# A recurrent cell on one core: the argument of one chunk's tanh in SBUF in place of PSUM

**Profiler page.** One profiled execution on the slowest core, in us unless ns is written; L12 is line 12 of the kernel. 1 busy time (PEld: TensorE's weight loads), 2 busy tenths in 40 slices (PEclk: granted clock), 3 DMA queues, 4 the chain that ended last, 5 costly groups with the idle time before them and its releaser, 6 DMA issues.

```text
span 2229.1 us, 157400 instructions
## 1 busy us (share of the span) xinstructions
PE 2054.1 (92%) x62504; PEld 1947.3 (87%) x62504; DVE 2050.8 (92%) x17923; ACT 1267.0 (57%) x8721; POOL 334.6 (15%) x785
## 2 busy tenths in 40 slices
PE   8999999999999999999999999999999999999997
PEld 8888888888888888888888888888888888888886
DVE  8999999999999999999999999999999999999998
ACT  5555555555555555555555555555555555555554
POOL 3111111111111111111111111111111111111110
PEclk9999999999999999999999999999999999999995
DMA  1000000000000000000000000000000000000000
GB/s 55 24 23 14 23 19 19 23 14 23 24 14 23 16 22 24 14 23 23 14 23 14 23 24 14 24 22 15 23 14 24 23 14 23 14 23 24 14 18 13
DMA packets 20748, 45.74 MB, mean 21 GB/s; under 512 B 2608, under 2 KB 2608, under 8 KB 20016
## 3 DMA queue, kind: packets, MB, share of 16 engines
q1 hardware_dynamic: 19584, 35.66, 4.9%
q10 hardware_dynamic: 432, 0.02, 0.0%
HBM read 18.89 MB, written 16.78 MB: 16 GB/s over the span
## 4 chain that ended last, share of the span: by engine, by line
DVE 47%; PE 39%; ACT 8%; issue 6%; DMA 0%; POOLq 0%; DVEq 0%
PE set_bank L314 38%; DVE aux_bank L509 20%; DVE aux_bank L499 15%; ACT aux_bank L384 8%; DVE aux_s L509 4%; DVE hist L446 4%; DVE hist L452 3%; PE in_bank L268 1%; PE set_bank L277 0%; DVE xpart L441 0%; DMA wz_whole<-wz_dram 0%; DVE wh_rest L429 0%; DVE wz_rest L429 0%; DVE zpart L475 0%; DVE wz_part L434 0%
## 5 line engine op out<-in xcount | busy, mean ns | idle before, releaser
L314 PE MATMUL set_bank<-hist,wh_part 128*128 128x24 bf16 x49152 | 1404.1, 173 | 154.7 <-DVE hist L452 151.8
L314 PEld LDWEIGHTS set_bank<-hist,wh_part 128*128 128x128 bf16 x49152 | 1305.5, 96 | 252.1 <-DVE hist L452 251.6
L384 ACT ACTIVATE aux_bank<-aux_bank 128x8 f32<-128x8 f32 x3072 | 497.8, 162 | 898.4 <-DVE aux_bank L499 898.4
L499 DVE TENSOR_REDUCE aux_bank<-set_bank 128x8 f32<-128x24 f32 x3072 | 587.8, 191 | 166.6 <-PE set_bank L314 138.2
L268 PE MATMUL in_bank<-xpart,wz_part 128*128 128x128 bf16 x9072 | 671.1, 217 | 0.2 <-issue 0.2
L452 DVE TENSOR_TENSOR hist<-hist 128x8 f32<-128x8 f32 x4092 | 613.2, 162 | 0.0
L509 DVE TENSOR_TENSOR_SCAN aux_bank<-aux_bank,zu 128x16 f32<-128x16 f32 x3072 | 595.6, 194 | 2.6 <-issue 2.2
L446 DVE TENSOR_TENSOR hist<-hist 128x8 f32<-128x8 f32 x4092 | 574.8, 161 | 0.0
L390 ACT ACTIVATE hist<-aux_bank 128x8 f32<-128x8 f32 x3072 | 540.9, 176 | 52.2 <-DVE aux_bank L509 2.5
L268 PEld LDWEIGHTS in_bank<-xpart,wz_part 128*128 128x128 bf16 x9072 | 517.4, 96 | 0.4 <-issue 0.4
L223 POOL TENSOR_TENSOR zpart<-zpart 128x128 f32<-128x128 f32 x504 | 201.8, 400 | 867.0 <-DVE zu L456 445.8
(11 more groups left out here) (31 smaller groups left out, 65.4 us busy)
## 6 DMA issues: line engine op xcount, KB each, us to landing
xpart<-x_dram SPq DMA_DIRECT2D x64, 256.0 KB, 3.2
y_dram<-ybuf SPq DMA_DIRECT2D x64, 256.0 KB, 2.1
wz_whole<-wz_dram SPq DMA_DIRECT2D x4, 256.0 KB, 4.5
wh_whole<-wh_dram SPq DMA_DIRECT2D x4, 256.0 KB, 5.8
alpha_s<-alpha_dram ACTq DMA_DIRECT2D x1, 2.0 KB, 3.1
hist<-h_dram ACTq DMA_DIRECT2D x1, 16.0 KB, 3.8
bias_s<-bias_dram ACTq DMA_DIRECT2D x1, 2.0 KB, 4.5
```

What stands on the lines that cost most here:

```text
L314: mm = pe.matmul(part_sets(j), w_block("h", w, j, k), upper(hist[:, before, :, cols(k)]), start=False, stop=(i == FINAL[j]), skip_group_ch ...
L384: nc.scalar.activation(gate_pairs(j)[:, 1::2], aux[j][:, SUM_AT:SUM_AT + B], ACT.Sigmoid)\
L499: dve.tensor_reduce(aux[j][:, SUM_AT:SUM_AT + B], part_sets(j).rearrange("p a c -> p c a"), AX.X, ALU.add).then_inc(pre_sum[j], 1)
```

**Timings so far.**

| | before |
|---|---|
| median of 3 runs | 2232.57 us (2231.11 to 2233.02) |
| the profiled execution, time | 2231.01 us |
| its span | 2229.1 us |
| PE busy | 2054.1 us (92%) |
| DVE busy | 2050.8 us (92%) |
| ACT busy | 1267.0 us (57%) |
| POOL busy | 334.6 us (15%) |
| chain that ended last | DVE 47%, PE 39%, ACT 8%, issue 6% |

**Computes.**

```python
def step(h, z_t):
    gate = sigmoid(h @ Wh.T + z_t @ Wz.T + b)
    h_new = tanh(h * leak + gate * z_t)      # leak = 1 - alpha
    return h_new, h_new
y = x + scan(step, h0, x)                    # every z_t is x at step t
```

**Modification.** The scan of chunk 3 writes its pairs to a new SBUF tile of 128x16 float32, and the tanh of chunk 3 reads them there. The gates and the sum of chunk 3 stay in its PSUM bank; the other chunks are as they were.

```diff
         aux_s = sb("aux_s", [P, AUX_COLS], fp32)
+        arg_s = sb("arg_s", [P, 2 * B], fp32)
...
         def arg_pairs(j):
-            return aux[j][:, ARG_AT:ARG_AT + 2 * B]
+            return arg_s[:, :] if j == CH - 1 else aux[j][:, ARG_AT:ARG_AT + 2 * B]
```

**Forecast.** Latency closes a loop of about 2.14 us, run 1,024 times. A front gain of 0 to 8 ns a step, partly eaten at pass 24, sums to about minus 1 us: 2231.5 us, range 2222 to 2243.

**After the run.** The kernel needs nearly the same time, 0.25% less.

| | before | after |
|---|---|---|
| median, 13 runs each | 2231.97 us (2230.84 to 2233.08) | 2226.39 us (2224.81 to 2228.76) |
| the profiled execution, time | 2231.01 us | 2227.55 us |
| its span | 2229.1 us | 2225.6 us |

The ratio is 0.9975, with a 95% interval of 0.9967 to 0.9983: 5.6 us less, or 5.5 ns in each of 1,024 steps. The bounds are clear of 1, so the change is small but real.

The account below looks back on a forecast made before the run.

Parts of the forecast that it names:

- the sum of about 1 us: Whole kernel: front gain and pass 24 delay together give minus 1 us or so over 1,024 steps, near no change.
- The loop: Closed step of about 2.14 us: TensorE's last products, chunk 3's sum, sigmoid, scan, chunk 0's third part, next step's products.
- The scan's price: Chunk 3's scan, still reading gates from PSUM but writing SBUF, should end about 9 ns sooner.
- the delay of chunk 3's last part: Chunk 3's tanh reads SBUF, 33 ns longer; less the scan's 9, its second and third parts come about 24 ns later.
- The slack forecast at pass 24: TensorE's 24th of 48 products needs the last third part: 20 to 60 ns of slack against 24, most delay hidden.
- the second part's length: Chunk 0's second part on VectorE, begun at 1101.06, was taken as about 0.16 us long.
- the sizing of the front: Chunk 0's third part, behind chunk 3's scan, may start sooner: 0 to 8 ns a step allowed.
- two holders of the third part: Chunk 0's third part stands behind chunk 3's scan and must also wait for the second part; an earlier start is unsure.
- The other half of the sum: At pass 24: most of the 24 ns delay is hidden, but a front gain eats that slack too.

**Why the prediction came out right in range and too small in size.**

The prediction gave 2231.5 us, in a range of 2222 to 2243, as near no change, with 0.28 for faster. The time was 2226.39 us: inside the range, on the faster side by more than its noise. The range is 21 us wide and holds a change of 5.6 us as well as none, so that it held says little for the sum of about 1 us.

**The main cause: the scan's shorter write.** Chunk 3's scan takes 190 ns when it writes SBUF, where it took 198. The instruction right behind it on VectorE computes the third part of chunk 0's new state, which releases TensorE's next step; it ends 5.4 ns sooner, counted from the end of chunk 0's second part (206.2 to 200.8 ns in the mean). Of the scan's 8 ns, 2 go to products that take longer and 1 each to the third part's distance behind the scan and to TensorE's first load, and the whole step falls from 2144 to 2139 ns in the median. Over 1,023 seams between steps that is 5.1 us, and 5.6 were measured (3.8 to 7.4 by the interval). With the write moved alone, and chunk 3's tanh reading a constant in its old bank, the kernel took 2223.99 us against 2230.79; with the tanh's read moved alone, of a constant in the new tile, 2232.08 against 2230.79, no gain; with the same change made for chunk 2, whose scan has no such instruction behind it, 2230.43 against 2230.79.

**What was right.** The loop was named, and the trace adds up to it: TensorE's products, chunk 3's sum, sigmoid and scan, chunk 0's third part, TensorE again. The scan's price (about 9 ns less forecast, 8 measured) and the delay of chunk 3's last part (about 24 ns forecast, 22 measured, from 1785 to 1807 ns behind the start of the step's first reduce) were well sized. The slack forecast at pass 24, the first product that needs that part, was 20 to 60 ns; the trace has 76 - 54 = 22, the lower end. One reading was off without weight: the second part's length was taken as 0.16 us, and its row has 0.17. The tanh's longer read agrees in sign with the Trainium skill, "VectorE: DVE Perf Modes", section on the TRN2 errata, whose table gives ScalarE a fixed 224 cycles from SBUF against 172 from PSUM; at its 1.2 GHz that is an estimate of 43 ns, and the trace has 31.

**The step that failed is the sizing of the front, the gain ahead of TensorE's first load: "I allow 0 to 8 ns a step".** It measured 5.4. The prediction saw two holders of the third part, the scan ahead of it and its wait for the second part, and left open which came last; so little of it was left in the sum. The trace of the kernel before held the answer. Elsewhere, with no scan ahead of it, a third part ends 201 ns behind its second (chunks 1 and 3, before), and chunk 0's itself 200 once the scan ends sooner. Before, chunk 0's ended 206 behind, and in 96 of 100 steps 63 to 64 behind the scan. So the scan held it, with 5 ns to gain until the wait took over. Freed of the wait (computed from the whole state, so that the true third part is left out), the third part of the kernel before did not move, and the time was 2230.96 us against 2232.37, the same within the interval; freed of it in the changed kernel, it ended 192 ns behind.

**The other half of the sum was too dear.** The prediction set the delay at pass 24 against the gain at the front and kept about 1 us of the two, with no price for either. The load of pass 24 is indeed 6.7 ns late (32.0 for 25.3), but a load starts some 23 ns ahead of its product, and the products lost about 2 ns a step: their busy time grew by 2.1 us in all. That a gain at the front eats this slack was right, and shows where the gain is larger: with the third part freed in the changed kernel the seam gave 14.8 us, and 7.9 came back as longer products.

What stays open: why the third part follows 56 ns behind the end of a scan that writes SBUF, and not 63. No run separated it. Nor do the times settle what the tanh's longer read costs in the changed kernel: the trace says about 2 us, and the intervals of the changed kernel (0.9967 to 0.9983) and of the write alone (0.9960 to 0.9981) overlap. Whether freeing the third part makes the changed kernel faster as a whole is open too: with it freed the ratio was 0.9953 to 0.9978, which overlaps as well.

**What to carry to other kernels.**

In a closed loop of small instructions, ask of the one that releases the next round which of its holders ends last, its own wait or the instruction ahead of it on its engine: compare its distance to each with that of its sisters (here the third parts of the other chunks) in the same trace, and take from the sisters how much is to be gained until the other holder takes over. Move a tile between memories by what stands behind its writer and its reader: here the same move paid 5.6 us at the scan ahead of the seam and nothing one chunk earlier. A price on the reader costs only what is over its slack, and TensorE's loads, which here start 23 ns ahead of their products, take up part of that.

**What the runs showed of the hardware that was not expected.**

- An instruction on VectorE that starts 107 ns behind a scan's start, while the scan still runs, had its end set by the scan's end: 63 to 64 ns behind a scan that writes PSUM, in 96 of 100 steps with a wait of its own and in all but one without, and, without that wait, 56 behind one that writes SBUF. Its recorded length changes with it, 155, 148 or 141 ns for the same operation.
- A second wait put ahead of TensorE's first load, on something that was long there, raised the time from the third part's end to the first load from 53 to 115 ns, and the first product started 31 ns behind its load in place of 4; the kernel's time rose by 3.9%. In the trace the wait that ends last, for the third part, then stands in an instruction of its own (EVENT_SEMAPHORE, 51 ns, from 39 ns behind the third part's end), and the load carries the other.
- A load of weights that came 6.4 to 6.7 ns late cost the products behind it about 2 ns, one 14 ns late about 9.
